# Indirect transfers of a capped mixture of experts without a bound: empty slots get rows of their own

### What does this kernel compute?

```
e1, e2 = the two experts of token t, m1, m2 = their weights        (4096 tokens)
place(t, c) = number of earlier choices of the same expert         (kept if place < 512)
slot(e, place) -> x = tokens[t]
y = relu(x @ experts_inter[e]) @ experts_out[e]                    (128 -> 512 -> 128)
moe[t] = sum over the kept choices c of m_c * y_c[t] + (weight of expert 7) * x[t]
X[t] += layernorm(moe[t])
```

### Which lines change?

The indirect transfers carry no bound. The output table grows by 128 rows, which nothing reads. An empty slot in partition p scatters to the extra row p, and its number for the gather is cut to 4095, the last token. `xe` is not zeroed any more. The last cast of `route` becomes a minimum of the same size.

```diff
@@ constant_table
+    c[:, C_TRASH] = 2 * NT + P + p
@@ route, VectorE
-            lk(dve.tensor_scalar(empty[:], who[:, 0, :], 0.0, float(BEYOND), ALU.is_equal, ALU.mult),
+            lk(dve.tensor_scalar(empty[:], who[:, 0, :], 0.0, cst[:, C_TRASH:C_TRASH + 1], ALU.is_equal, ALU.mult),
...
-            lk(dve.tensor_copy(idx_out[:], to[:, 0, :]), dve.tensor_copy(idx_in[:], to[:, 1, :]))
+            lk(dve.tensor_copy(idx_out[:], to[:, 0, :]),
+               dve.tensor_scalar(idx_in[:], to[:, 1, :], float(NT - 1), None, ALU.min))
@@ route, GpSimd
-            pool.memset(xe[:], 0.0).then_inc(s_zero, 1)
-            pool.wait_ge(s_zero, 3)
+            pool.wait_ge(s_zero, 2)
@@ capped_mixture, GpSimd, gather(e) and scatter(e)
                     pool.indirect_dma_start(xe[:, e % 3, c, :], None, yd,
-                                            bass.IndirectOffsetOnAxis(ap=idx_in[:, t:t + 1], axis=0),
-                                            bounds_check=NT - 1, oob_is_err=False).then_inc(s_xe[e % 3], 16)
+                                            bass.IndirectOffsetOnAxis(ap=idx_in[:, t:t + 1], axis=0)).then_inc(s_xe[e % 3], 16)
...
                     pool.indirect_dma_start(od, bass.IndirectOffsetOnAxis(ap=idx_out[:, t:t + 1], axis=0),
-                                            res[:, e % 2, c, :], None, bounds_check=2 * NT - 1, oob_is_err=False)\
+                                            res[:, e % 2, c, :], None)\
                         .then_inc(s_sent[e % 2], 16)
@@ build
-        od = nc.dram_tensor("expert_outputs", [2 * NT, D], F32).ap()
+        od = nc.dram_tensor("expert_outputs", [2 * NT + P, D], F32).ap()
```

More of the change, by code:

```diff
@@ L67 @@
 C_CODE = C_P + 1
-C_ALL = C_CODE + 28
+C_TRASH = C_CODE + 28
+C_ALL = C_TRASH + 1
 def constant_table():
@@ L1553, in _, with route @@
             dve.tensor_copy(w["bias1"][:], turned[:, 1, 0:NE])
-def route(nc, cst, chosen, idx_in, idx_out, pick, noop, xe, yd, od):
+def route(nc, cst, chosen, idx_in, idx_out, pick, noop, yd, od):
     T, LATE, BY_ACT, QUAD = NTILE, slice(NTILE - 2 * TC, NTILE), 17, NTILE // 4
@@ L1694, in _ @@
             sp.wait_ge(s_zero, 1)
-            span = od.rearrange("(k p r) d -> k p (r d)", p=P, r=1024 // D)
+            span = od[0:2 * NT, :].rearrange("(k p r) d -> k p (r d)", p=P, r=1024 // D)
             for k in range(span.shape[0]):
@@ L1742 @@
 NSLOT = CAP * (NE - 1) // P
-BEYOND = 1 << 20
 def gated_layer(nc, X, XB, cst, cstb, split, norm, router):
@@ L2175, in _ @@
             sp.wait_ge(s_sent[1], 16 * TB * 3)
-            rows = od.rearrange("(c t p) d -> c p t d", c=2, p=P)
+            rows = od[0:2 * NT, :].rearrange("(c t p) d -> c p t d", c=2, p=P)
             for n in range(NBLK):
@@ L2418, in build @@
         noop = sb("noop", [P, NTILE], F32)
-        route(nc, cst, chosen, idx_in, idx_out, pick, noop, xe, yd, od)
+        route(nc, cst, chosen, idx_in, idx_out, pick, noop, yd, od)
         capped_mixture(nc, idx_in, idx_out, pick, noop, xe, XB, X, cst, cstb, wi, wo, out, yd, od)
```

### What does the profiler show before the change?

The page is one execution under the profiler, slowest core; times in us unless marked ns, Lnnn a source line. Parts: engine busy times, 40 slices in busy tenths (PEclk is TensorE's granted clock), DMA queues, the critical chain, the costliest instruction groups (busy, mean ns, idle before and its releaser), DMA issues. The chain is left out here.

```text
span 1267.6 us, 33680 instructions
## 1 busy us (share of the span) xinstructions
PE 1133.9 (89%) x11822; PEld 635.8 (50%) x11822; DVE 989.1 (78%) x2700; ACT 853.0 (67%) x1834; POOL 663.7 (52%) x689
## 2 busy tenths in 40 slices
PE   3879999999999997999999999789999999937876
PEld 1334444444444443466666666435566666524652
DVE  2769999999999984788988889627999999873223
ACT  1458888888888886565556556338899999733214
POOL 3214344455343320465656656527888888735763
PEclk9989999999999999999999999889999999967997
DMA  4231111111111110000000000013112111032117
GB/s 114 62 94 31 33 30 28 32 33 30 30 32 33 30 33 6 2 2 2 1 2 2 2 2 1 1 28 93 46 50 54 46 38 38 19 116 58 48 45 199
DMA packets 83140, 48.91 MB, mean 39 GB/s; under 512 B 17111, under 2 KB 80032, under 8 KB 82976
## 3 DMA queue, kind: packets, MB, share of 16 engines
q1 hardware_dynamic: 80496, 42.62, 13.0%
q0 software_dynamic: 1792, 3.70, 1.1%
q10 hardware_dynamic: 688, 0.46, 0.1%
HBM read 16.52 MB, written 10.26 MB: 21 GB/s over the span
## 5 line engine op out<-in xcount | busy, mean ns | idle before, releaser
L586 DVE TENSOR_REDUCE mxsS<-scoreS 128x2 f32<-128x512 f32 x512 | 328.6, 684 | 45.0 <-PE scoreS L694 39.8
L482 ACT ACTIVATE PTS<-stS 128x512 f32<-128x512 f32 x512 | 283.5, 591 | 58.8 <-PE stS L698 58.2
L1854 POOL TENSOR_TENSOR ghid<-gprod,ghid 128x512 f16<-128x512 f32 x144 | 165.4, 1160 | 122.8 <-ACT ghid L1967 121.2
L694 PE MATMUL scoreS<-QK 31*128 31x256 f16 x1024 | 171.9, 282 | 29.6 <-DVE mxsS L586 12.5
L894 POOL TENSOR_TENSOR PTP<-PTP,EP 128x512 f32<-128x512 f32 x128 | 162.9, 1285 | 57.8 <-ACT PTP L1073 57.6
L698 PE MATMUL stS<-QK 32*128 32x256 f16 x1024 | 168.1, 278 | 1.3 <-ACT PTS L482 1.3
L714 PE MATMUL pvS<-PTS,Vx 128*32 128x256 f32 x2048 | 140.5, 393 | 0.2
L1231 DVE TENSOR_SCALAR AP<-score_psP 128x768 int32<-128x768 int32 x128 | 121.5, 950 | 22.0 <-PE score_psP L1370 21.2
L1967 ACT ACTIVATE ghid<-gprod 128x512 f16<-128x512 f32 x144 | 90.0, 625 | 69.6 <-DVE gprod L2062 69.5
L694 PEld LDWEIGHTS scoreS<-QK 31*128 31x128 f16 x1024 | 53.2, 93 | 150.4 <-DVE mxsS L586 93.2
L1961 ACT ACTIVATE gsg<-gate_ps 128x512 f32<-128x512 f32 x144 | 84.7, 588 | 55.8 <-PE gate_ps L1904 55.2
(11 more groups left out here) (324 smaller groups left out, 2254.0 us busy)
## 6 DMA issues: line engine op xcount, KB each, us to landing
QK<-HLS SPq DMA_DIRECT2D x384, 32.0 KB, 1.9
QK<-HLP SPq DMA_DIRECT2D x192, 32.0 KB, 1.9
expert_outputs<-tzero SPq DMA_DIRECT2D x8, 512.0 KB
cgot<-expert_outputs SPq DMA_DIRECT2D x16, 256.0 KB, 5.0
tokens<-XB SPq DMA_DIRECT2D x16, 128.0 KB, 2.7
out_dram<-X SPq DMA_DIRECT2D x8, 256.0 KB, 2.3
wi<-L_ffn_experts_inter_dram SPq DMA_DIRECT2D x1, 1792.0 KB, 8.4
wo<-n_L_ffn_experts_out_dram SPq DMA_DIRECT2D x7, 256.0 KB, 3.4
```

The costliest lines, as they stand in the source:

```text
L482: act.activation(PT[:, n % NPT, :], st_ps[:, (NS * t + n) % 3, :], ACT.Exp, scale=SCALE).then_inc(s_exp, 1)
L586: dve.tensor_reduce(mxs[:, u // 4, :, at], score_ps[:, n % 2, :].rearrange("p (c s) -> p c s", c=TC), AX.X, ALU.max).then_inc(s_max, 1)
L694: scored = pe.matmul(score_ps[:, k, cols], QK[part, new, g, 0, rows], QK[part, new, g, 1, :], start=True, stop=True)
L1854: pool.tensor_tensor(hid[:, n // FC % NHID, 1, c, :], prod[:, n % NPROD, :], hid[:, n // FC % NHID, 0, c, :], ALU.subtract).then_inc(s_hid, 1)
```

### How fast was the old version?

| What | before |
|---|---|
| median of 3 runs (lowest to highest) | 1263.33 us (1262.66 to 1266.44) |
| the profiled execution, its span | 1267.6 us |
| TensorE busy, VectorE busy | 1133.9 us (89%), 989.1 us (78%) |
| ScalarE busy, GpSimd busy | 853.0 us (67%), 663.7 us (52%) |
| indirect gathers: 28, busy | 28.4 us |
| indirect scatters: 28, busy | 27.9 us |
| clearing `xe` with a memset, once | 1.4 us |

### What did the forecast say?

GpSimd, issuing indirect transfers back to back from 1178.22 us, was taken to set the pace where the change acts. A gain of 32 x 0.04 = 1.3 us from 1263.33 us gave 1262.0 us, range 1254.5 to 1265.5 us.

### What happened to the run time?

Run time stayed within half a per cent, down by 0.33%.

The changed kernel's median is 1263.29 us (1257.43 to 1278.66), beside 1266.88 us (1260.71 to 1270.45) for the kernel before, 20 runs each. The ratio is 0.9967, with a 95% interval from 0.9952 to 0.9981, that is 4.2 us less, between 2.4 and 6.1 us. It leaves out two runs of the changed kernel, 1277.11 and 1278.66 us, which fell in a slower state of the chip, and so it isn't the quotient of the two medians. On the 1263.33 us of the three runs ahead that is about 1259.2 us.

What follows compares the result with a forecast made beforehand.

Steps and rivals of the forecast that it cites:

- The memset is off the path: In `route`: the dropped 1.39 us memset ends 11 us before the first gather, so removing it gains nothing.
- No empty slots to speak of, no added traffic: Indirect transfers: 56 of 128 rows make the queue's 3.70 MB, so slots are nearly full and redirecting empty ones adds nothing visible.
- The bound's price per transfer, 0.04 us: GpSimd's indirect transfers: dropping the bound saves an estimated 0.04 us of each one's 1.30 us, judged from the 0.30 us gap.
- 32 transfers on the path: Of 56 transfers, 24 up to the last gather and 8 scatters of the last two experts count: 32 x 0.04 = 1.3 us.
- The 24 transfers up to the last gather: Transfers GpSimd issues back to back from 1178.22 us on; each one's saving was said to shorten the path.
- TensorE's pace: First experts: TensorE, not GpSimd, sets the pace there, so cheaper transfers gain nothing.
- The likeliest case: Whole kernel: 1262.0 us, from 32 transfers each 0.04 us cheaper, a gain of 1.3 us.
- The larger chance: Whole kernel: 0.62 for a change within 0.3%, beside 0.30 for faster and 0.08 for slower.
- The rival: Transfers on GpSimd: checking also sits in the 1.0 us instruction, 0.15 us each, gaining 4.8 us, to 1258.5 us; about one in four.
- The way to slower: Last scatter: changed row sending makes it land later, adding about 4 us to TensorE's wait, 1267.5 us; slower had chance 0.08.

### Why was the prediction right in its direction and too small?

**The main cause.** The change made the kernel 0.33% faster, 4.2 us (2.4 to 6.1 us). The bound on the 56 indirect transfers accounts for 2.6 us and the dropped memset for 1.3 us, by lengths of stretches in one trace each of eight kernels: the two of the comparison and six with parts of the change put back or moved. With the memset at its old place `route`, from its first cast to the first gather, took 25.60 to 25.71 us (three kernels); without it, or with it run earlier, 24.24 to 24.41 us (five kernels): 1.3 us. For the bound, the four kernels with all transfers bounded stand against the two with none:

- first gather to first scatter: 23.35 to 23.61 us against 22.39 and 22.56 us, 1.0 us;
- from there to the fourth expert's first scatter: 31.43 to 31.47 us against 30.57 and 30.56 us, 0.9 us;
- from there to the last scatter: 23.68 and 23.58 us against 22.89 us where TensorE kept its clock, 25.21 and 25.27 us against 24.52 us where it did not, 0.7 us in both cases.

2.6 + 1.3 = 3.9 us, inside the measured interval. The timed medians don't separate the two parts. Beside the kernel before, the changed kernel with the bound put back stood at 0.9982, with the memset put back at 0.9973, with both at 0.9984, and the kernel before with its memset moved at 0.9971. Each interval is 5.5 to 7.2 us wide and holds what the stretches give (0.9990, 0.9980, 1.0000, 0.9990), but all four ratios lie below it, by 0.9 to 2.4 us. So the split rests on the stretches. From the last scatter to the end every kernel took 34.0 to 34.7 us, in no order that follows the bound.

**The memset is off the path: wrong.** The prediction read the 11 us between the end of the 1.39 us memset and the first gather as slack. GpSimd had slack; VectorE had not. While GpSimd cleared `xe`, one of the 47 VectorE instructions that write `tin_row`, which usually take 0.24 us, took 2.3 us, and the longest took 1.0 us without the memset. With the memset moved into a wait of GpSimd's ahead of those instructions, `route` took 24.36 us with the memset still in it. The Trainium skill, in "SBUF — State Buffer", section "Who interferes with whom", has the rule that a VectorE operation in a two-port mode and a GpSimd operation share a port pair, and that whichever starts first keeps it for its whole instruction while the other fully blocks. The trace agrees: beside the memset, which ran from 1142.08 to 1143.47 us, the VectorE bf16 `tin_row` instructions under way (one SBUF tensor against a scalar) didn't end before 1143.52 us. It also shows why 2.3 us and not 1.4 us: the long one had started at 1141.22 us, when GpSimd was still at the instruction ahead of the memset.

**No empty slots to speak of, no added traffic: right.** The queue of the indirect transfers shows 1792 packets and 3.70 MB in both pages, all 56 x 128 rows. With bound and memset both put back but the new indices and the 128 extra rows kept, the stretches up to the fourth expert's scatter came within 0.1 us of the kernel before's.

**The bound's price per transfer, 0.04 us: right on average, in the wrong place.** Four gathers and four scatters issued back to back fell from 10.48 to 10.19 us, 0.036 us each. But the 0.30 us issue gap that the estimate started from did not move; the price sits in the instruction, 54 ns of a gather and 21 ns of a scatter. The estimate was near by luck.

**32 transfers on the path: this term was mis-sized, 1.3 us against 2.6 us.** The 24 transfers up to the last gather gave 0.9 us, as counted. Two things were missing. First, the stretch of the first three experts was said to run at TensorE's pace. It runs at both paces, which lie within some tenths of a microsecond: in the five kernels with bounded gathers there the first result came 22.53 to 22.86 us after the first gather, in the three without 22.12 to 22.35 us, 0.4 us. With the bound put back on those twelve gathers alone it came at 22.86 us. Second, a transfer that has waited for its data starts later with a bound: 0.82 us behind the end of VectorE's product against 0.27 us at the first scatter, and 0.77 against 0.27 us at the sixth expert's (result 1223.47 us, scatter 1224.24 us before; 1220.15 and 1220.42 us after). The fifth expert's scatter shows it too, but the path runs past it through TensorE. With the bound put back on the scatters alone the start was 0.84 us again. Back to back none of it shows, as the gap stays at 0.30 us; behind a wait it is bare, twice on the path, 1.05 us. What GpSimd does in it no trace shows. Then 0.4 + 0.9 + 0.55 + 0.5 + 0.2 (eight last scatters, 9.09 against 8.91 us) gives 2.6 us.

**The likeliest case and the range.** The forecast of 1262.0 us was 0.1% below the time before; the measured gain is three times that, and about 1259.2 us on the same scale, inside 1254.5 to 1265.5 us. The larger chance was put on a change within 0.3%; the measured 0.33% lies at that bound, its interval on both sides. The rival, in which the checking also sits in the instruction and costs 0.15 us, was priced at 4.8 us and came near the total. It had the place right and the size wrong: the instructions became 0.054 and 0.021 us cheaper, and the rest of the gain is the start behind a wait and the memset. The way to slower, last scatters that land 4 us later (1263.33 + 4 is 1267.3 us and not the 1267.5 us given), did not occur: TensorE went on 2.30 us after the last scatter's start in both kernels.

**What stays open.** `route` began at 1123.9 to 1133.8 us in the eight profiles, early where the mean granted clock of the span was 0.964 to 0.966 and late where it was 0.948. The changed kernel's profile was 1.5 us ahead there. Whether the new constant column, which shifts later tiles by four bytes a partition, has any part in that can't be told from this spread; with only it, the indices and the rows left of the change, the time stood at 0.9984 (0.9963 to 1.0006) of the kernel before.

Open too is whether the change has a part in the slow products for the fifth expert, 5.36 us where others took 3.74 us. They follow neither bound nor memset: with both put back they were slow, with the memset alone put back they were not. But neither the profile of the kernel before nor that of its variant has them, and of the changed kernel and its five variants five have. What those six share are the new indices, the constant column and the extra rows, and eight profiles are too few to tell this from chance. If the change does bring them, it pays 1.6 us for it that the 3.9 us leave out.

### What carries over to other kernels?

Slack behind an instruction on one engine doesn't make it free. See whether another engine was held in that window, by the longest instruction of a group beside its median (2305 against 236 ns here). Price an argument of a transfer twice, once where transfers run back to back and once behind a wait, and count the waits that lie on the path. Where runs scatter by more than the effect, let lengths of stretches between two fixed instructions decide.

### What did the runs show of the hardware?

- A bound on an indirect transfer of 128 rows cost GpSimd 54 ns (gather) and 21 ns (scatter) in the instruction and nothing in the gap, and 0.5 to 0.55 us in the start of a scatter that had waited.
- A GpSimd memset of 1.39 us held VectorE's bf16 `tin_row` instructions: one lasted 2.305 us, and although the next one started at 1142.11 us, 0.03 us into the memset, none ended before it. Run earlier, beside other VectorE instructions, the same memset cost `route` nothing that shows (24.36 us against 24.24 to 24.41 us without it).
- TensorE's products for the fifth expert took 3.74 us or 5.36 us, from a stretch at 1.2 GHz of the granted clock. The waits just before were 2.5 to 3.0 us in both cases (2.54 to 2.88 us in the three profiles without the fall, 2.52 to 2.98 us in the five with it), with bounded kernels and unbounded ones in both groups. This 1.6 us is larger than most terms above, and comparing the two profiles alone it cancels the bound's gain behind the first scatter.
